# Mask row sums by one-hot products on TensorE, and the relation table on its two row halves

**Trace summary.** How to read it: one execution, slowest core, us unless ns; L and a number is a source line. 1 busy time by engine, 2 the same in 40 slices (tenths; PEclk the granted TensorE clock), 3 DMA queues, 4 the chain that set the end, 5 groups by cost and what they waited for, 6 DMA issues and landing times. The chain is left out here.

```text
span 22093.8 us, 169337 instructions
## 1 busy us (share of the span) xinstructions
PE 4195.7 (19%) x40127; PEld 3349.2 (15%) x40127; DVE 11655.4 (53%) x30742; ACT 4618.3 (21%) x6161; POOL 13296.2 (60%) x14057
## 2 busy tenths in 40 slices
PE   2666400000003100033000251000540002560001
PEld 2444300000002100022000251000530002520001
DVE  7888633323332488874555574454745454723333
ACT  0444300000000488841000250000630001610000
POOL 0677677767774566634777416777147775117775
PEclk7888755555555555555555675555765555755555
DMA  3111122212221244423666563333744334722221
GB/s 131 45 48 45 47 53 53 51 48 53 51 53 28 76 149 150 150 98 96 191 189 188 184 242 94 103 103 97 260 132 105 104 103 130 275 101 52 51 53 37
DMA packets 1356382, 2328.45 MB, mean 105 GB/s; under 512 B 973753, under 2 KB 987628, under 8 KB 1343772
## 3 DMA queue, kind: packets, MB, share of 16 engines
q1 hardware_dynamic: 876668, 1339.96, 18.5%
q0 software_dynamic: 447392, 568.69, 11.9%
q10 hardware_dynamic: 32256, 419.08, 4.7%
HBM read 1339.42 MB, written 987.31 MB: 105 GB/s over the span
## 5 line engine op out<-in xcount | busy, mean ns | idle before, releaser
L1167 POOL DMA_INDIRECT rows<-table,index x4704 | 4440.9, 944 | 2006.5 <-issue 1500.0
L2238 POOL DMA_INDIRECT rows<-table,index x4704 | 4501.5, 957 | 1534.7 <-issue 1504.3
L1189 DVE TENSOR_TENSOR_SCAN rows<-keep,carry,rows 128x28 f32<-128x28 f32 x10752 | 1930.7, 257 | 4015.3 <-DMA rows<-table,index 4015.3
L2292 DVE TENSOR_TENSOR_SCAN own<-keep,carry,fill 128x28 f32<-128x28 f32 x10752 | 1930.6, 264 | 766.6 <-DMA fill<-fill 766.6
L1003 POOL DMA_INDIRECT src_spare<-send,rank_i x1568 | 1508.9, 962 | 1082.3 <-DVE rank_i L917 595.5
L1244 POOL DMA_INDIRECT rows<-scanned,index x588 | 558.2, 949 | 2125.0 <-ACT index L1232 1947.7
L1660 POOL DMA_INDIRECT rows<-table,index x1568 | 1484.1, 947 | 533.1 <-issue 488.4
L1270 PE MATMUL extra<-carry,spills 128*128 128x64 f32 x1176 | 270.6, 423 | 6592.8 <-DVE spills L1253 6592.8
L2303 DVE TENSOR_TENSOR fill<-rows,own 128x1792 f32<-128x1792 f32 x168 | 339.5, 2021 | 2114.1 <-DMA rows<-table,index 2114.1
L1270 PE MATMUL extra<-mask_carry,spills 128*128 128x1 f32 x588 | 130.9, 351 | 6405.8 <-DVE spills L1253 6405.8
L2224 ACT ACTIVATE index<-from_dst 128x28 int32 x168 | 38.0, 226 | 5874.6 <-DVEq L2308 5766.2
(11 more groups left out here) (362 smaller groups left out, 16072.7 us busy)
## 6 DMA issues: line engine op xcount, KB each, us to landing
scanned<-sums ACTq DMA_DIRECT2D x56, 4620.0 KB
rows<-table,index POOLq DMA_INDIRECT x10976
scanned<-rows SPq DMA_DIRECT2D x168, 896.0 KB
fill<-fill SPq DMA_DIRECT2D x168, 896.0 KB, 9.9
xrows<-rows SPq DMA_DIRECT2D x168, 896.0 KB
rows<-xrows SPq DMA_DIRECT2D x168, 896.0 KB, 4.6
low<-low_maps SPq DMA_DIRECT2D x168, 896.0 KB
scanned<-sums ACTq DMA_DIRECT2D x168, 896.0 KB
```

The lines of the kernel that those rows point to most:

```text
L1167: pool.indirect_dma_start(out=rows[s][:, k, :], out_offset=None, in_=table, in_offset=at_rows(index[s][:, k:k + 1])).then_inc(c.gathered[s ...
L1189: st.mark(nc.vector.tensor_tensor_scan(rows[s][:, :, f], keep[s][:], rows[s][:, :, f], carry[:, f:f + 1], ALU.mult, ALU.add))
L2238: pool.indirect_dma_start(out=rows[s][:, k, :], out_offset=None, in_=c.table2, in_offset=at_rows(index[s][:, k:k + 1])).then_inc(c.gathere ...
L2292: st.mark(nc.vector.tensor_tensor_scan(own[:, :, f], keep[s][:], fill[s][:, :, f], carry[:, f:f + 1], ALU.mult, ALU.add))
```

**Timings so far.**

| | us |
|---|---|
| median of three runs | 22078.99 |
| profiled execution | 22095.81 |
| its span in the trace | 22093.8 |
| GpSimd busy | 13296.2 (60%) |
| VectorE busy | 11655.4 (53%) |
| ScalarE busy | 4618.3 (21%) |
| TensorE products busy | 4195.7 (19%) |
| TensorE weight loads busy | 3349.2 (15%) |

**Reference program.**

```python
# third layer, l = 0, 1, 2
f1 = relu(x[row] @ nb_W[l] + nb_b[l])
f2 = relu(x[col] @ self_W[l] + self_b[l])
h = relu(concatenate([f1, f2], axis=1) @ att1_W[l] + att1_b[l])
log_alpha = (h @ att2_W[l] + att2_b[l])[:, 0]
mask = clip(sigmoid(log_alpha) * (ZETA - GAMMA) + GAMMA, 0, 1)
rowsum = segment_sum(mask, row, num_segments=n) + 1e-06
d_inv_sqrt = clip(rowsum ** (-0.5), 0, 10)
vals = mask * d_inv_sqrt[row] * d_inv_sqrt[col]
x = segment_sum(vals[:, None] * x[col], row, num_segments=n)
out = out + x
# fourth layer
xproj = einsum('ni,rio->rno', feat, weight)      # 16 relations
agg = segment_sum(xproj[etype, src], dst, num_segments=n)
return agg + h_bias + feat @ loop_weight
```

**Patch.** In `edge_logits` ScalarE now applies the sigmoid to each step's logits, VectorE clips them and builds, for the step's 28 columns, a one-hot map of the low digit of each edge's source node (`own_low`) and the mask placed at its high digit (`masked`), and TensorE adds their products into one PSUM tile, `row_sums`. The phase that scanned the masks, the `node_sums` over them and `split_norm` go; `norms_of` takes their place, and `weighted_sum` brings the norms into node order while it runs. The buffers of the one-hot maps in the first layer become single, and `sums` uses memory of `y`. In `relation_table` the features of two node columns are transposed together onto 128 partitions, and each pair of products takes partitions 0 to 63 and 64 to 127; the weights are loaded, twice, at the start of the kernel.

```diff
+            (c.w3[0:D, :, :], a["L3_gnn_weight"].rearrange("r i o -> i r o")),
+            (c.w3[D:P, :, :], a["L3_gnn_weight"].rearrange("r i o -> i r o")),
...
-def edge_logits(c, l, order, logit):
+def edge_logits(c, l, order, mask, row_sums):
...
+        iota = c.ps("iota", [P, P], ctx=ctx)
+        nothing = c.sb("nothing", [P, P], ctx=ctx)
+        own_low = c.sb("own_low", [P, K, P], ctx=ctx)
+        masked = c.sb("masked", [P, K, NC], ctx=ctx)
...
+                def squash(i, s):
+                    here = bass.ds(2 * K * i + s * K, K)
+                    act.wait_ge(c.computed[s].sem, c.computed[s].at(i + 1))
+                    nc.scalar.activation(mask[:, here], mask[:, here], ACT.Sigmoid, bias=c.b2[l][:])\
+                        .then_inc(c.compared.sem, 1)
+                stage(0, 0)
+                with act.Fori(0, EIT - 1) as i:
+                    stage(i, 1)
+                    squash(i, 0)
+                    stage(i + 1, 0)
+                    squash(i, 1)
+                stage(EIT - 1, 1)
+                squash(EIT - 1, 0)
+                squash(EIT - 1, 1)
...
+                            sp.wait_ge(c.moved_in[1 - s].sem, c.moved_in[1 - s].at(32 * i + 32 * s))
                             sp.sem_inc(c.sp_turn.sem, 1)
-                            sp.dma_start(low[s][:], everywhere(c.lows_d, at, P)).then_inc(c.fetched[s].sem, 16)
-                            sp.dma_start(high[s][:], everywhere(c.highs_d, at, NC)).then_inc(c.fetched[s].sem, 16)
+                            sp.dma_start(low[:], everywhere(c.lows_d, at, P)).then_inc(c.fetched[s].sem, 16)
+                            sp.dma_start(high[:], everywhere(c.highs_d, at, NC)).then_inc(c.fetched[s].sem, 16)
...
+            @block.tensor
+            def _(pe):
+                pe.wait_ge(c.dve_gave.sem, c.dve_gave.at(1))
+                pe.sem_inc(c.pe_turn.sem, 1)
+                nc.tensor.matmul(row_sums[:, 0:NC], nothing[:], nothing[:, 0:NC], start=True, stop=False,
+                                 skip_group_check=True)
+                with pe.Fori(0, 2 * EIT) as t:
+                    pe.wait_ge(c.summed.sem, c.summed.at(t + 1))
+                    pe.sem_inc(c.pe_turn.sem, 1)
+                    for k in range(K):
+                        last = nc.tensor.matmul(row_sums[:, 0:NC], own_low[:, k, :], masked[:, k, :],
+                                                start=False, stop=False, skip_group_check=True)
+                    last.then_inc(c.tallied.sem, 1)
+                nc.tensor.matmul(row_sums[:, 0:NC], nothing[:], nothing[:, 0:NC], start=False, stop=True,
+                                 skip_group_check=True).then_inc(c.pe_gave.sem, 1)
...
+                        st.then(nc.vector.tensor_reduce(mask[:, here], fill[s][:], AX_X, ALU.add))
                         dve.sem_inc(c.computed[s].sem, 1)
+                        dve.wait_ge(c.tallied.sem, c.tallied.at(2 * i + s))
+                        nc.vector.tensor_tensor(own_low[:], spread(c.src_low[:, here][:, :, None], [P, K, P]),
+                                                spread(iota[:][:, None, :], [P, K, P]), ALU.is_equal)
+                        dve.wait_ge(c.compared.sem, c.compared.at(2 * i + (s + 1)))
+                        st.then(nc.vector.tensor_scalar(mask[:, here], mask[:, here], ZETA - GAMMA, GAMMA, ALU.mult, ALU.add))
+                        st.then(nc.vector.tensor_scalar(mask[:, here], mask[:, here], 0.0, 1.0, ALU.max, ALU.min))
+                        for k in range(K):
+                            this = bass.ds(2 * K * i + (s * K + k), 1)
+                            last = nc.vector.tensor_scalar(masked[:, k, :], iota[:, 0:NC], c.src_high[:, this],
+                                                           mask[:, this], ALU.is_equal, ALU.mult)
+                        last.then_inc(c.summed.sem, 1)
...
+                for to, op, by in ((c.src_high, ALU.arith_shift_right, LOGB), (c.src_low, ALU.bitwise_and, P - 1)):
+                    st.then(nc.vector.tensor_scalar(part[:], recs[:, :, 0], by, None, op))
+                    st.then(nc.vector.tensor_copy(to[:], part[:]))
...
+def norms_of(c, row_sums, by_digits, pieces):
+    with ExitStack() as ctx:
+        rest = c.sb("rest", [P, NC], ctx=ctx)
+        def work(nc, st, by_act):
+            st.then(nc.vector.tensor_scalar(by_digits[:], row_sums[:, 0:NC], 1e-6, None, ALU.add))
+            by_act(ACT.Sqrt, by_digits[:], by_digits[:])
+            st.then(nc.vector.reciprocal(by_digits[:], by_digits[:]))
+            st.then(nc.vector.tensor_scalar(by_digits[:], by_digits[:], 0.0, 10.0, ALU.max, ALU.min))
+            st.then(nc.vector.tensor_copy(pieces[:, 0, :], by_digits[:]))
+            st.then(nc.vector.tensor_tensor(rest[:], by_digits[:], pieces[:, 0, :], ALU.subtract))
+            st.then(nc.vector.tensor_copy(pieces[:, 1, :], rest[:]))
+            st.then(nc.vector.tensor_tensor(rest[:], rest[:], pieces[:, 1, :], ALU.subtract))
+            st.then(nc.vector.tensor_copy(pieces[:, 2, :], rest[:]))
+        vector_phase(c, work)
...
+        sums = [y[:, K * s:K * s + K, :] for s in range(2)]
...
+            @block.gpsimd
+            def _(pool):
+                pool.wait_ge(c.act_gave.sem, c.act_gave.at(1))
+                pool.dma_start(c.norm_d.rearrange("(h l) -> h l", l=P), blocks[:]).then_inc(c.moved_by_pool.sem, 16)
+                pool.wait_ge(c.moved_by_pool.sem, c.moved_by_pool.at(16))
+                pool.dma_start(norm[:].rearrange("p c a -> p (c a)"), c.norm_d.rearrange("(p n) -> p n", n=NC))\
+                    .then_inc(c.moved_by_pool.sem, 16)
+                pool.wait_ge(c.moved_by_pool.sem, c.moved_by_pool.at(32))
...
+                nc.tensor.transpose(turn[:], by_digits[:], c.ident[:]).then_inc(c.pe_gave.sem, 1)
...
-            edge_logits(c, l, order, mask)
             with ExitStack() as ctx2:
-                scan = c.sb("scan", [P, EC], ctx=ctx2)
-                def masks(nc, st, by_act):
-                    by_act(ACT.Sigmoid, mask[:], mask[:], c.b2[l][:])
-                    st.then(nc.vector.tensor_scalar(mask[:], mask[:], ZETA - GAMMA, GAMMA, ALU.mult, ALU.add))
-                    st.then(nc.vector.tensor_scalar(mask[:], mask[:], 0.0, 1.0, ALU.max, ALU.min))
-                    st.then(nc.vector.tensor_tensor_scan(scan[:], order.keep[:], mask[:], 0.0, ALU.mult, ALU.add))
-                    st.then(nc.vector.tensor_copy(mask_carry[:], scan[:, EC - 1:EC]))
-                vector_phase(c, masks, [(c.mask_d[0:EP, :].rearrange("(p j) a -> p (j a)", j=EC), scan[:])])
-            node_sums(c, order, c.mask_d, mask_carry, norm)
-            def norms(nc, st, by_act):
-                flat = norm[:].rearrange("p c a -> p (c a)")
-                st.then(nc.vector.tensor_scalar(flat, flat, 1e-6, None, ALU.add))
-                by_act(ACT.Sqrt, flat, flat)
-                st.then(nc.vector.reciprocal(flat, flat))
-                st.then(nc.vector.tensor_scalar(flat, flat, 0.0, 10.0, ALU.max, ALU.min))
-            vector_phase(c, norms)
-            split_norm(c, norm, pieces)
-            weighted_sum(c, order, mask, pieces, c.scanned, c.carry)
+                row_sums = c.ps("row_sums", [P, 512], ctx=ctx2)
+                edge_logits(c, l, order, mask, row_sums)
+                norms_of(c, row_sums, by_digits, pieces)
+            weighted_sum(c, order, mask, pieces, by_digits, norm, y, c.scanned, c.carry)
...
+    B = 2 * NK
+    U = NIT
+    cuts = [(0, 4), (4, NK)]
     with ExitStack() as ctx:
-        w = c.sb("w3", [D, N_RELS, D], ctx=ctx)
-        side = [c.sb(f"side{s}", [P, NK, D], ctx=ctx) for s in range(2)]
-        turned = [c.sb(f"turned{s}", [D, NK, P], ctx=ctx) for s in range(2)]
-        ready = [c.sb(f"ready{s}", [P, NK, N_RELS * D], ctx=ctx) for s in range(2)]
-        turn = c.ps("turn", [D, NK + 1, P], ctx=ctx)
-        half = [[c.ps(f"half{g}_{b}", [P, HALF], ctx=ctx) for b in range(3)] for g in range(2)]
+        side = [c.sb(f"side{s}", [P, NK, 2 * D], ctx=ctx) for s in range(2)]
+        turned = [c.sb(f"turned{s}", [P, NK, P], ctx=ctx) for s in range(2)]
+        ready = [c.sb(f"ready{h}", [P, 2 * (hi - lo), N_RELS * D], ctx=ctx) for h, (lo, hi) in enumerate(cuts)]
+        turn = [c.ps(f"turn{s}", [P, NK + 1, P], ctx=ctx) for s in range(2)]
+        half = [[c.ps(f"half{g}_{b}", [P, HALF], ctx=ctx) for b in range(2)] for g in range(2)]
...
+                for u in range(U):
+                    if u + 1 < U:
+                        place(u + 1)
+                    for k in range(NK):
+                        h = part_of(k)
+                        if k == 3 and u + 1 < U:
+                            copy_turned(u + 1)
+                        if k == cuts[h][0]:
+                            act.wait_ge(c.stored[h].sem, c.stored[h].at(16 * u))
+                        for g in range(2):
+                            act.wait_ge(c.pe_gave2.sem, c.pe_gave2.at(B * u + 2 * k + g + 1))
```

(160 more changed lines are left out.)

68 lines of the change are left out of this document (24 added, 44 removed).

**Estimate beforehand.** It took GpSimd's gathers to pace the passes and TensorE the relation table; 22,079 - 357 (serial phases) - 140 (relation table) + 20 (loads, lists) = 21,602 us. It predicted 21,610 us, range 21,480 to 21,850 us.

**Effect.** Change in run time: -2.4%.

The kernel takes 21553.3 us, the median of four runs (21544.12 to 21555.48 us), against 22077.86 us before in the same comparison. The ratio is 0.976, with a 95% interval of 0.9743 to 0.9777. The medians differ by 524.6 us.

A forecast was written before the change was run, and what follows sets the result against it.

The forecast's parts named there:

- the two places: The third layer's three passes over the edges with the serial phases after them, and the relation table.
- its two gains: 3 x 119 = 357 us from the serial phases after the last logits, and 140 us from the relation table.
- its costs: New loads at the kernel's start and two more lists: some 20 us.
- 38 us stay: Of 157 us between last logits and weighted sum in each layer, a tail of 38 us was to remain.
- the norms at 16 us: Part of the tail before the weighted sum: norms take 16 us, as in the kernel before.
- Its 12 us for VectorE's last step: Part of the tail after the last logits: 12 us of VectorE for the last step.
- its 10 us for the products: Part of the tail: 28 f32 products of the last step, 10 us at the relation table's rate.
- the passes keep their length: Third layer's three edge passes: GpSimd's gathers set the pace, and some 12 us fit VectorE's 17.1 us free per step.
- The way to the other side: Short operations take 0.58 us, VectorE sets the pace, halves gain nothing: kernel near 22,260 us; slower given 0.11.
- the forecast's own 12 us for the work: Per step of a pass: a 3.9 us comparison, 7.3 us of short operations and a round trip to ScalarE.
- The relation table's gain: Relation table from 356 to about 215 us, 140 us gained, if row halves multiply at once; otherwise almost nothing.
- the pair's 1.82 us: Relation table: 98 pairs of products at 1.82 us each, the time of one product before.

**Why the prediction was right, and where its terms were off.**

The forecast was 21,610 us (21,480 to 21,850 us), faster; measured were 21553.3 us. The direction, the two places and their order of size were right, three terms were mis-sized. By the traces its two gains were put 31 and 77 us too low and its costs 33 us too low; that these errors partly cancel is luck.

- **The main cause** is the serial work that left the path between the last logits and the weighted sum: masks, a scan, 98 gathers of node sums and the splitting of norms. That stretch fell from 156 to 27 us in each of three layers, 388 us of the 551 us between the two profiled executions. With the mask sums alone and the old relation table the kernel took 21744.58 us, 0.984 of before. The relation table on the two row halves brought 217 us more, and 53 us were given back elsewhere. The forecast had 357 us, since it let 38 us stay: it took the norms at 16 us, as long as they took before with their round trip through memory, and they took 5 us, because that trip now runs beside the weighted sum. Its 12 us for VectorE's last step measured 12.8, its 10 us for the products 9.2.
- **That the passes keep their length** was right for the reason given. VectorE had 17.1 us free in a step by its waits for gathered rows and node rows, the new work took 12.4 us of them (forecast: some 12 us), and 4.7 us are left. The passes of the second and third inner layer last 1990.8 and 1990.6 us, as before. With 7.8 us more VectorE work in a step (one comparison made three times) they took some 2171 us and the kernel 22146.86 us, longer than before the change; with the work cut to one column of a step's 28 they did not get shorter. The way to the other side that the forecast named, 28 short operations at 0.58 us each in place of 0.26, is thus a real one: they took 0.29 us. Its price of 3 us over the room left out the round trip to ScalarE; by the forecast's own 12 us for the work it would be 12 + 28 x 0.32 - 17.1 = 3.9 us in a step.
- **The relation table's gain** was forecast at 140 us, if the two row halves multiply at once. They do: in the trace the passes of a pair start 3 to 73 ns apart. The Trainium skill, "TensorE: Matmul & The Clock Gate", section "The mechanism" in Part 3, describes such products in different row groups as running at once with starts about 4 ns apart; this trace agrees that they run at once, with starts of the pairs up to 73 ns apart. But the stage fell by 217 us, from 381 to 164 us. The step that was mis-sized is the pair's 1.82 us, the pace of one product at the granted 0.50 of the kernel before; that the clock could rise was no term of the sum. A product shows as two passes, and in the first two pairs, at 0.50, a pass began every 0.85 us on average, 1.71 us for a pair. From the third pair on the granted clock was 0.99 over 13 us and 0.91 in the mean of the 127 us after, and where it was full the second pass of a pair began 0.43 to 0.50 us behind the first. With both products on one row half the clock stayed at 0.50, the products ran one after the other and the stage took 363 us. The pairs alone, at the first ones' 1.71 us, would make 98 x 1.71 = 168 us of products, an estimate from those rows; at the higher clock all copies of the stage were done in 141 us. What holds them there is no longer TensorE alone: ScalarE and VectorE, which copy, wait 66.9 us together for the stores of the table to free their buffers, and 93.6 us together for products, in part while the clock is back at 0.50 after such a wait.
- **The costs** were put at 20 us and came to 53 us. The way to the third layer's first gather, with the new loads and lists, took 7 us longer in the profiled execution; in the other kernels with these lists it took 6 to 22 us longer, so the forecast's 20 us is not refuted there. The first inner layer's pass, which also makes and stores maps, became 22 us longer, and this the forecast did not have: it let all three passes keep their length. It is not VectorE's room that ran out, since VectorE still waits 4.1 us in each step of that pass. With one column of a step's 28 tallied that pass took 2052.9 us, so the new work causes it, and the time lies in GpSimd's pauses. GpSimd pauses once in 112 gathers; before, each of the 13 pauses of this pass took 2.1 to 2.2 us, now five take 6.3 us and one 4.3 us, 23 us more. With one column tallied all 13 are back at 2.0 to 2.2 us.

The timeline of one such pause in that pass, after the change (start us, us, engine, line; the idle time ahead of the gather in brackets):
```profile
10745.34 0.37 SPq L2286 DMA_DIRECT2D high_maps<-high  x1
...
10751.82 2.02 DVE L2346 TENSOR_TENSOR fill<-rows,own 128x1792 f32<-128x1792 f32 x1 [7.10 <-DMA rows<-table,index]
...
10753.60 0.94 POOL L2261 DMA_INDIRECT rows<-table,index  x1 [6.26 <-issue]
```
The store of a map is started 2 us before the pause begins, at 10747.3 us. VectorE now comes to the maps later in a step, so that the store, which went out 11 us before the rows were there, goes out 7 us before. The order holds in all six traces of this case: in this one, in that with the mask sums alone and in that with both products on one row half, each of the 16 pauses of 6.2 to 6.3 us of this pass has the store 2.0 us ahead of it, and the two of 4.2 and 4.3 us have it 1.4 us ahead. Where the store went out 0.7 us ahead, 9 us or more ahead, or behind the pause's start, the pause took 2.0 to 2.3 us. No run moved the store by itself, so that the store lengthens the pause is argued from this order, and why stays open.

The 11 us in the weighted sums and what follows them stay open; in the other kernels with the new mask sums it is 3 to 9 us. The 13 us after the fourth layer's first gather go with the granted clock of one stage and not with the new work in the passes. Windows of the last projection, whose code is the same, before and then after:
```profile
21954.00:21969.00 15.00, 14.52 (x118) 12.73 (x116) 3.73 (x6) 7.17 (x11) 0.00 (x0) 1.00 0.00 0
21972.00:22005.00 33.00, 31.94 (x140) 27.52 (x138) 4.35 (x7) 7.33 (x10) 0.00 (x0) 0.50 0.00 0
```
```profile
21391.00:21406.00 15.00, 15.00 (x67) 12.79 (x67) 1.86 (x3) 4.13 (x6) 0.00 (x0) 0.50 0.00 0
21406.00:21453.00 47.00, 46.06 (x203) 39.73 (x203) 6.21 (x10) 11.45 (x16) 0.00 (x0) 0.50 0.00 0
```
Before, its first part ran at the full granted clock, after, all of it at half, and a group of seven node columns takes 2.73 us at 1.00 and 4.81 us at 0.50. Five groups at the faster pace and one between make some 11 us of the 13 us. The clock of this stretch differs between executions: from the last gather to the end it took 295.3 us with the mask sums alone, as before, 308.0 us after, and 280.5 us with one column tallied, where all groups ran at 1.00. Why it was granted in the one execution and not in the other was not tried.

**What to carry to other kernels.**

Work can move into a pass for nothing as far as the slack of the engine that gets it, and that slack is read from the engine's waits in that pass, in microseconds per step, pass by pass: here 17.1 us took 12.4 us for nothing in two passes of three, and another 7.8 us cost 594 us. In the remaining one VectorE had room as well, and the 22 us it lost came from another engine, whose pauses were longer where a store went out just ahead of them. What pays is not the moved work's own length but the serial phase that it replaces, with its gathers and round trips. Two products of 64 rows on the two row halves ran at twice the rate of one half at the same granted clock of 0.50 (a pass of both every 0.85 us, where one half has one pass in that time), and here the granted clock rose with them; then the copies waited for the stores as well as for products.

**What the runs showed of the hardware that was not expected.**

- TensorE, busy for 358.84 of 360 us with f32 products on 64 rows, was granted 0.50 of its clock all through. With two such products side by side on the two row halves it was granted 0.99 some 3 us after they began, and fell back to 0.50 five times after TensorE had stood idle; with both on the same half, busy without a gap, 0.50 again.
- GpSimd's pause once in 112 gathers took 6.2 to 6.3 us instead of 2.0 to 2.3 us where the store of a map had been started 2.0 us ahead of it, and not where it had been started 0.7 us ahead.
- ScalarE, switching between the sigmoid and copies inside the passes, loads a table 162 times, 1.283 us each (208 us); GpSimd waited for its staged indices once in a pass, as before, so this cost nothing here.
